# Transposing y earlier in the step, into the banks of the first attention product

### What does this kernel compute?

```python
xn = _ln(x, ln_w, ln_b)
q = softmax((xn @ Wq + bq).reshape(b, t, h, dh), axis=-1)
k = softmax((xn @ Wk + bk + (1.0 - src_mask) * -1000000.0).reshape(b, t, h, dh), axis=1)
v = ((xn @ Wv + bv) * src_mask).reshape(b, t, h, dh)
att = einsum('bnhd,bnhl->bhdl', k, v)
y = einsum('bnhd,bhdl->bnhl', q, att).reshape(b, t, d)
scale, shift = split((silu(emb) @ W_emb + b_emb)[:, None, :], 2, axis=2)
hh = _ln(y, ln2_w, ln2_b) * (1.0 + scale) + shift
out = x + silu(hh) @ W_out + b_out
```

### Which lines change?

Transposed y goes into `be` in place of `bv_`. On TensorE the transposes stand between the two k products (`c == 0`) and wait for ScalarE's copies of exp(k) out of `be` (`ek_d`); the first attention product, which also writes `be`, now waits for the scalings (`zs_d`). The q and v tiles 0 and 1 wait for the residual additions (`res_d`) of the group before that read `bv_`, and no more for the scalings. On VectorE both scalings stand between the two banks of k.

```diff
@@ z_scaled
-                        bv_[c][:, :].rearrange("p (b s) -> p b s", s=SEQ),
+                        be[c][:, :].rearrange("p (b s) -> p b s", s=SEQ),
@@ body of dve, in the loop over c
-                if O:
-                    z_scaled(i - 2)
+                    if O and c == 0:
+                        z_scaled(i - 2)
@@ qv_tile
-                    wait(pe, zs_d, 2 * (i - 2) + t + 1)
+                    wait(pe, res_d, 2 * (i - 3) + t + 1)
@@ y_transposed
-            def y_transposed(g):
+            def y_transposed(g, B):
                 wait(pe, yhat_d, 4 * g + 4)
                 for c in range(C):
-                    wait(pe, res_d, 2 * (g - 1) + c + 1)
+                    if B:
+                        wait(pe, ek_d, 2 * g + c + 3)
                     for t in range(T):
-                        last = nc.tensor.transpose(bv_[c][:, t * P:t * P + P], y_s[:, t, c * P:c * P + P],
+                        last = nc.tensor.transpose(be[c][:, t * P:t * P + P], y_s[:, t, c * P:c * P + P],
                                                    ident[:, :])
                     last.then_inc(yt_d, 1)
@@ body of pe, in the loop over c
-                if O:
-                    y_transposed(i - 2)
+                    if O and c == 0:
+                        y_transposed(i - 2, B)
@@ body of pe, ahead of the first attention product
                     wait(pe, ek_d, 2 * g + 2)
+                    wait(pe, zs_d, 2 * g)
                     wait_apart(pe, v_d, 4 * g + 4)
```

### What does the profiler show before the change?

The page is one execution under the profiler, slowest core; times in us unless marked ns, Lnnn a source line. Parts: engine busy times, 40 slices in busy tenths (PEclk is TensorE's granted clock), DMA queues, the critical chain, the costliest instruction groups (busy, mean ns, idle before and its releaser), DMA issues.

```text
span 331.8 us, 14388 instructions
## 1 busy us (share of the span) xinstructions
PE 314.4 (95%) x5644; PEld 269.4 (81%) x5644; DVE 278.8 (84%) x749; ACT 186.0 (56%) x360; POOL 198.8 (60%) x261
## 2 busy tenths in 40 slices
PE   3999999999999999999999999999999999998646
PEld 2487788988889898989888898989898898988645
DVE  4697789989897979899897979798898979786771
ACT  1428375565674847555656748465556657454340
POOL 2305238757666866757676768767576767657610
PEclk9999999999999999999999999999999999999777
DMA  7702100040404030130404040211204010201021
GB/s 249 250 0 66 53 15 4 4 129 2 128 5 126 0 96 30 44 82 0 126 0 126 0 126 0 73 54 35 92 0 126 0 63 0 66 4 65 2 66 63
DMA packets 19418, 19.68 MB, mean 59 GB/s; under 512 B 817, under 2 KB 18865, under 8 KB 19394
## 3 DMA queue, kind: packets, MB, share of 16 engines
q1 hardware_dynamic: 18144, 17.96, 17.4%
q10 hardware_dynamic: 1250, 1.39, 1.2%
HBM read 10.95 MB, written 8.39 MB: 58 GB/s over the span
## 4 chain that ended last, share of the span: by engine, by line
PE 85%; DVE 6%; POOL 3%; DMA 2%; issue 1%; ACT 1%; SPq 0%; POOLq 0%; DVEq 0%
PE bv L674 30%; PE bk L674 27%; PE by L674 13%; PE by L744 4%; PE bv L733 4%; PE by L776 4%; PE by L724 3%; DMA q_t<-in_wv 2%; DVE q_s L557 1%; DVE ystat L647 1%; DVE y_s L640 1%; POOL h_lo L243 1%; DVE xt_lo L578 1%; DVE qmax L552 1%; POOL y_s L350 1%
## 5 line engine op out<-in xcount | busy, mean ns | idle before, releaser
L239 POOL TENSOR_TENSOR z_s<-z_s,mod_shift 128x512 f32<-128x512 f32 x30 | 30.7, 1046 | 41.4 <-DVE z_s L565 41.4
L408 ACT ACTIVATE k_t<-k_t 128x512 f32<-128x512 f32 x32 | 20.2, 631 | 41.5 <-DVE k_t L591 41.5
L243 POOL TENSOR_TENSOR h_lo<-h_s,h_hi 128x512 fp32r<-128x512 f32 x30 | 38.1, 1295 | 5.7 <-ACT h_hi L434 4.7
L674 PE MATMUL bv<-w_o_hi,h_hi 128*128 128x256 f32 x128 | 35.3, 297 | 4.5 <-ACT h_hi L434 4.5
L358 POOL TENSOR_TENSOR x_all<-x_all,bo_all 128x1024 f32 (+1 forms) x16 | 38.6, 2411 | 0.0
L391 ACT ACTIVATE xt_hi<-by 128x512 fp32r<-128x512 f32 x32 | 17.5, 595 | 36.8 <-PE by L744 36.8
L587 DVE TENSOR_REDUCE kmax<-bk 128x8 f32<-128x512 f32 x32 | 22.1, 691 | 16.6 <-PE bk L674 16.1
L350 POOL TENSOR_SCALAR y_s<-y_s,yr 128x256 f32<-128x256 f32 x62 | 34.0, 563 | 2.6 <-POOL yr L347 2.2
L674 PE MATMUL bv<-w_o_lo,h_hi 128*128 128x256 f32 x128 | 35.0, 294 | 0.0
L440 ACT ACTIVATE xhat<-x_all,xr 128x256 f32 (+1 forms) x64 | 33.1, 591 | 2.6 <-POOL xr L333 2.6
L345 POOL TENSOR_TENSOR yr<-yr,neg_half 128x4 f32<-128x4 f32 x16 | 16.2, 1014 | 30.4 <-DVE yr L654 30.4
(11 more groups left out here) (106 smaller groups left out, 840.1 us busy)
## 6 DMA issues: line engine op xcount, KB each, us to landing
x_all<-in_x SPq DMA_DIRECT2D x16, 512.0 KB, 4.3
out<-x_all SPq DMA_DIRECT2D x15, 512.0 KB, 3.2
z_s<-in_w_emb ACTq DMA_DIRECT2D x1, 512.0 KB, 8.4
h_s<-in_w_emb ACTq DMA_DIRECT2D x1, 512.0 KB, 10.0
out<-x_all SPq DMA_DIRECT2D x2, 256.0 KB, 2.1
y_s<-in_wk SPq DMA_DIRECT2D x1, 256.0 KB, 3.0
q_t<-in_wq SPq DMA_DIRECT2D x1, 256.0 KB, 5.0
th<-in_cond_t ACTq DMA_DIRECT2D x1, 256.0 KB, 6.7
```

The lines of the kernel that those rows point to most:

```text
L239: return eng.tensor_tensor(z, z, mod_shift[:, c, span(g, GB)].unsqueeze(2).broadcast_to([P, GB, SEQ]), ALU.add)
L243: return eng.tensor_tensor(h_lo[:, c, :], h_s[:, c, :], h_hi[:, c, :].bitcast(fp32), ALU.subtract)
L408: nc.scalar.activation(k_t[:, par, c, :], k_t[:, par, c, :], ACT.Exp).then_inc(kexp_d, 1)
L674: return nc.tensor.matmul(dst, lhsT, rhs, start=start, stop=stop)
```

### How long did it take before?

| | before |
|---|---|
| median of 3 runs | 332.34 us |
| the profiled execution | 333.64 us |
| its span | 331.8 us |
| PE (TensorE matmul) busy | 314.4 us, 95% |
| DVE (VectorE) busy | 278.8 us, 84% |
| ACT (ScalarE) busy | 186.0 us, 56% |
| POOL (GpSimd) busy | 198.8 us, 60% |
| granted TensorE clock, mean | 0.979 |
| PE's share of the chain that ended last | 85% |

### Faster or slower?

New time over old: 1.0077, so slower.

The change makes the kernel slower: 335.03 us (median of 20 runs, 332.82 to 337.68) against 332.61 us (20 runs of before beside them), a ratio of 1.0077, 95% interval 1.0055 to 1.0097. Timed once more beside the kernel before it was 1.0052, 1.0035 to 1.0069. So the loss is 1.7 to 2.6 us. The profiled execution took 336.49 us, its span 334.7 us.

The account below looks back on a forecast made before the run. TensorE was taken to set the pace, so only its own work or new waits could matter. The terms 332.34 + 0.2 (loop) + 0.1 (last steps) - 0.1 (very end) gave about 332.5 us, range 331.8 to 334.0 us.

Parts of the forecast that it names:

- no stand in the steady state: Loop: TensorE stays busy, scalings end about 0.5 us before the attention products that now wait for them; 0 us.
- Its rival: Loop: 0.5 us margin before attention used up, PE stands 0.2 us in 14 turns, 335.3 us; slower by over 0.5%: 0.14.
- a small cost in each step of the loop: Loop: one more wait on PE costs perhaps 0.02 us a turn, 0.2 us in all.
- first step: "so both are there": Mid-loop: normalized y (176.30 us) and e_k (177.18 us) are ready before the moved transposes at about 177.6 us.
- second step: the wait ahead of the attention product: Last steps: attention at 306.37 us now waits for scalings that ended at 306.40 us; 0.1 us more.
- next to nothing at the very end: Very end: VectorE paces the scalings, so freeing the second transpose from the residual gains at most 0.1 us.

### Why was the prediction wrong: the loop was read right, its two ends were not?

**The measured loss, and its main cause.** The changed kernel takes 1.0077 (1.0055 to 1.0097) and, timed again, 1.0052 (1.0035 to 1.0069) of the time before: 1.7 to 2.6 us. In the traces it comes mainly from TensorE standing at the two ends of the software pipeline: the first step that has a y to transpose (step 2) is 0.6 us longer, and in the second attention product of the step before last (step 16) TensorE stands 0.8 us. With the first of these steps put back to its old order and banks the kernel took 1.0021 of before (1.0003 to 1.0040), with the last two steps put back 1.0018 (0.9999 to 1.0037), with both put back 1.0014 (0.9988 to 1.0041); all three intervals lie below that of the first timing.

**Right: no stand in the steady state.** The prediction put the scalings' end 0.5 us before the first attention product that now waits for them (0.4 us by its own times, 180.85 and 162.93 + 18.3 us); the trace after has 0.67 us late in the loop. No wait for the scalings shows in the loop; the one stand there, 0.46 us with no releaser inside a first attention product of step 4, is missing from the second trace. Its rival, a stand of 0.2 us in each of 14 steps for 335.3 us, named almost the measured time by luck: nothing of the kind happens.

**Roughly right: a small cost in each step of the loop.** It allowed 0.02 us a step for one more wait, 0.2 us in all. From one set of transposes of exp(k) to the same nine steps later it was 164.75 us before (285.27 - 120.52), and 164.98 and 164.88 us in two traces of the changed kernel: 0.01 to 0.03 us a step, 0.2 to 0.3 us over 13 steps. With the new order but the old banks and waits it was 165.04 us, so the order brings it and not the added wait; what in the order does was not isolated. The two steps at the loop's entry were longer too in the first trace of the changed kernel, by 0.43 us, of which 0.38 us are a longer stand without a releaser (0.46 against 0.08 us); in its second trace they took 36.76 us against 36.89 us before, so this is not counted as the change's.

**Wrong, first step: "so both are there".** That normalized y is ready when the transposes come one k product earlier was read from one step in mid-loop, where y ended 1.3 us ahead (176.30 against 177.6 us), and taken for every step; the sum has no term for the first. In the first step with a y to transpose, the step ahead of it has no output product, and 2.80 us of TensorE's work that hides VectorE and GpSimd is missing. There the second k product was the cover. The trace before had it (y normalized on GpSimd; the second k product; the transposes of y):

```profile
47.69 2.19 POOL L350 TENSOR_SCALAR y_s<-y_s,yr 128x256 f32<-128x256 f32 x4
...
49.35 0.39 PE L674 MATMUL bk<-n_all,sel 128*128 128x512 f32 x1
...
50.98 1.04 PE L733 MATMUL bv<-ident,y_s 128*128 128x128 f32 x8
```

y ended at 47.69 + 2.19 = 49.88 us, and the second k product, in whose place the transposes come, began at 49.35 us, a gap of 0.53 us. Measured: that step took 19.44 to 19.49 us in all seven traces that have it changed, and 18.81 to 18.83 us in the three that don't.

**Wrong, second step: the wait ahead of the attention product priced at 0.1 us in the last steps.** The product does start only 0.14 us later in relation to the work before it, as forecast. What the prediction left out is the supply of instructions behind the wait. The next block of instructions arrives 1.25 us after that product began, against 0.04 us before the change, and 16 matmuls into the second attention product TensorE stands 0.79 us with no releaser, in both traces of the changed kernel. With the last two steps put back and the wait on the scalings alone added to them, TensorE stood 0.67 us there; with a wait of the same form that was long met it did not stand. That an unmet wait there brings the stand is thus shown. How it does is inferred: the packet moves by 1.2 us though the product moves by 0.14 us, which fits a TensorE sequencer that runs ahead of the engine, asks for the next block in passing, and is held back by the wait. The profile doesn't show the sequencer itself.

From the first attention product of that step to the last step's first scaling the changed kernel takes 0.44 us longer than before (12.27 against 11.83 us), with a mean granted clock of 0.86 against 0.71 in that stretch; four traces with the stand have 12.27 to 13.06 us and six without it 11.65 to 12.07 us. The clock differs from trace to trace in the last steps, so what the stand costs is known only as roughly 0.4 to 1 us.

The Trainium skill (Runtime: NRT & Kernel Launch, Instruction fetch mechanics) says that the sequencer fetches its next 16 KiB block while it executes the current one and that crossing a boundary is mostly hidden. The packets of 0.02 MB in the trace agree with the block; that it is hidden holds in these last steps of the kernel before, and not behind the new wait.

**Right: next to nothing at the very end.** It gave at most 0.1 us for the second transpose that no longer waits for the residual. From the last step's first scaling to the end of the span it is 13.65 us after and 13.60 us before: no gain.

**How well the sum closes.** In the traces the lag that the change brings each time is 0.63 us in the first step concerned, 0.27 in the loop, and 0.14 + 0.44 + 0.05 at the end: 1.5 us. The second timing, 1.7 us (1.2 to 2.3), agrees; of the first, 2.6 us (1.8 to 3.2), about 1 us stays open, 0.43 us of which may be the loop's entry that was longer in one trace and not in the other. Another 0.94 us of the profiled difference arose before the change acts and is no part of it. With step 2 alone changed the kernel took 0.9997 of before (0.9973 to 1.0021), and the kernels with the unmet and the long met wait took 1.0033 and 1.0028 of before with intervals that overlap: parts of this size lie within the timing's uncertainty. That they exist is shown by the traces, and their sizes are the traces' too, that of the last steps a rough one.

### What carries over to other kernels?

Read the slack of a moved operation in the first and the last steps of a software pipeline too: there a stage is missing, and with it the work that hides others. A wait placed ahead of a long run of short instructions can cost more than its own length (here 0.8 us of stand for a product that starts 0.14 us later), since the instructions behind it can come later too; look for stands without a releaser and for the packets of the instruction queue near them. Taking a wait off an engine that was never stopped by it gains nothing. And near the ends of a kernel compare the granted clock before two stretches are compared by their length.

### What did the runs show of the hardware beyond that?

The same 13 matmuls of the first step's k products took 3.63 us in the trace before (from 17.04 us) and 5.08 us in the trace after (from 17.41 us), before the change acts and with a recorded clock of 1.00 in both stretches: in the first, those of 512 columns soon started 0.23 us apart and lasted 0.40 us, in the second most of them started 0.43 us apart and lasted 0.63 us. That is the ratio seen in the last steps between the two levels of the clock, where matmuls of 256 columns started 0.12 us apart at 1.00 and 0.21 us apart at 0.50. So the recorded clock doesn't show every slow stretch. It may account for part of the 0.94 us lag at the start; whether it has to do with the spread of 2.4 us among the 20 runs of the kernel before (331.71 to 334.14 us), which is as large as the effect under study, isn't shown.
